# Experts on raw rows, statistics of the attention output by ScalarE

## The diff under test

The experts' matmuls take the uncentered, unscaled rows. The centering is multiplied into the expert weights once (a second matmul in the preparation), and the factor 1/sqrt(var + eps) into the gates of the experts, but not into those of the bias, which therefore gets a gate set of its own and a second matmul (`ebq`). The scaled copy `xT`, its turn back and its copy out are gone. DVE's gates have three PSUM banks where they had two, and the turned gates share the bank of the other turn. ScalarE's four affine parts stand at four places of its step. In `softmax_apply` the sum of each row comes from DVE's addition, and the squares about the mean from a ScalarE pass; GpSimd scales the weights that ScalarE scaled.

```diff
+        @block.gpsimd
+        def _(pool):
+            nc.gpsimd.memset(part, -1.0 / CH).then_inc(s.part, 1)
+            pool.wait_ge(s.part, 1)
+
+            def step(k, u):
+                i, two, _, _ = chunk(k, u, 2)
+                if live(i):
+                    if after(i, 2):
+                        pool.wait_ge(s.z, i - 1)
+                    nc.gpsimd.tensor_tensor(zw[two], m.work[:, cols(pair_of(k, u, 2)[0], P)],
+                                            r.fq[:, cols(i, 1)].to_broadcast([P, P]), ALU.mult).then_inc(s.zw, 1)
+                i, _, _, _ = chunk(k, u, 0)
+                if live(i):
+                    pool.wait_ge(s.y, i + 1)
+                    nc.gpsimd.tensor_tensor(r.nmean[:, cols(i, 1)], total[:, cols(i, 1)], part, ALU.mult).then_inc(s.mean, 1)
+            steps(pool, 4, step)
...
-                    dve.wait_ge(s.z, i + 1)
-                    nc.vector.tensor_tensor(m.Y[:, cols(i)], m.Y[:, cols(i)], zP[two][:, :], ALU.add).then_inc(s.y, 1)
-                i, _, _, _ = chunk(k, u, 0)
-                if live(i):
-                    dve.wait_ge(s.y, i + 1)
-                    nc.vector.bn_stats(r.st[:, cols(i, 6)], m.Y[:, cols(i)])
-            steps(dve, 4, step)
+                i, two, _, _ = chunk(k, u, 0)
+                dve.wait_ge(s.z, i + 1)
+                nc.vector.scalar_tensor_tensor(m.Y[:, cols(i)], zP[two][:, :], 1.0, m.Y[:, cols(i)], ALU.mult, ALU.add,
+                                               accum_out=total[:, cols(i, 1)]).then_inc(s.y, 1)
+            steps(dve, 0, step)
+
+        @block.scalar
+        def _(act):
+            def step(k, u):
+                i, two, _, _ = chunk(k, u, 0)
+                act.wait_ge(s.mean, i + 1)
+                if after(i, 2):
+                    act.wait_ge(s.sq, i - 1)
+                nc.scalar.activation(sqP[two][:, :], m.Y[:, cols(i)], ACT.Square, bias=r.nmean[:, cols(i, 1)],
+                                     accum_out=r.m2[:, cols(i, 1)]).then_inc(s.sq, 1)
+            steps(act, 0, step)
+            act.wait_ge(s.sq, NCH)
...
-                                         xs[two][h * C:(h + 1) * C, :]).then_inc(dupd[four], 16)
+                                         xst[four][h * C:(h + 1) * C, :]).then_inc(dupd[four], 16)
...
-                    nc.gpsimd.tensor_tensor(e3(gate), e3(gate), spread(rec, E), ALU.mult).then_inc(s.g, 1)
+                    nc.gpsimd.tensor_tensor(
+                        gates[:, n:3 * n].rearrange("p (c g e) -> p c g e", c=2, e=E),
+                        e3(gate).unsqueeze(1).to_broadcast([P, 2, G, E]),
+                        rec.unsqueeze(1).unsqueeze(3).to_broadcast([P, 2, G, E]), ALU.mult).then_inc(s.g, 1)
                     pool.wait_ge(s.g, SPLITS * pair + 3)
+                    nc.gpsimd.tensor_tensor(e3(gates[:, 0:n]), e3(gates[:, n:2 * n]), spread(factor, E),
+                                            ALU.mult).then_inc(s.g, 1)
+                    pool.wait_ge(s.g, SPLITS * pair + 4)
                     if after(i, 2):
                         pool.wait_ge(s.gtp, 2 * pair)
-                    nc.gpsimd.tensor_tensor(part(0, 3), copies(gate, 3), zeros(3), ALU.add).then_inc(s.g, 1)
-                    pool.wait_ge(s.g, SPLITS * pair + 4)
-                    nc.gpsimd.tensor_tensor(f3(r1), f3(gate), part(0, 1)[:, :, 0, :], ALU.subtract).then_inc(s.g, 1)
-                    nc.gpsimd.tensor_tensor(part(1, 3), copies(gate, 3), part(0, 3), ALU.subtract).then_inc(s.g, 1)
-                    pool.wait_ge(s.g, SPLITS * pair + 6)
-                    nc.gpsimd.tensor_tensor(part(2, 2), copies(r1, 2), part(1, 2), ALU.subtract).then_inc(s.g, 1)
+                    nc.gpsimd.tensor_tensor(part(0, 3), copies(gates, 3), zeros(3), ALU.add).then_inc(s.g, 1)
+                    pool.wait_ge(s.g, SPLITS * pair + 5)
+                    nc.gpsimd.tensor_tensor(copies(rest, 2), copies(gates, 2), part(0, 2), ALU.subtract).then_inc(s.g, 1)
+                    nc.gpsimd.tensor_tensor(part(1, 3), copies(gates, 3), part(0, 3), ALU.subtract).then_inc(s.g, 1)
+                    pool.wait_ge(s.g, SPLITS * pair + 7)
+                    nc.gpsimd.tensor_tensor(part(2, 2), copies(rest, 2), part(1, 2), ALU.subtract).then_inc(s.g, 1)
...
             def step(k, u):
                 gates_out(k, u, ND)
-                i, two, _, _ = chunk(k, u, 5)
-                if live(i):
-                    act.wait_ge(s.xsp, i + 1)
+                affine(k, u, 0)
+                i, two, _, _ = chunk(k, u, 6)
+                if live(i):
+                    norm.square(act, i)
+                i, two, four, pair = chunk(k, u, 7)
+                if live(i):
+                    act.wait_ge(s.gn, i + 1)
+                    if after(i, SIDES):
+                        act.wait_ge(s.cen, i - SIDES + 1)
+                        act.wait_ge((s.xb0, s.xb1)[two], 16 * (pair - 1))
+                        act.wait_ge(*dup_done(k, u, 7 - SIDES))
+                    nc.scalar.copy(xst[four], turnP[:, :]).then_inc(s.te, 1)
+                gates_out(k, u, ND + 1)
+                i, two, _, _ = chunk(k, u, 2)
+                if live(i):
+                    act.wait_ge(s.gtp, i + 1)
                     if after(i, 2):
-                        act.wait_ge(*dup_done(k, u, 3))
-                    nc.scalar.copy(xs[two], turnP[:, :]).then_inc(s.xs, 1)
-                gates_out(k, u, ND + 1)
+                        act.wait_ge(s.mo, NU // 2 * (i - 1))
+                    nc.scalar.copy(gT[two], gtP[:, :]).then_inc(s.gt, 1)
+                affine(k, u, 1)
+                i, two, four, pair = chunk(k, u, 6)
+                if live(i):
+                    norm.rstd(act, i, two, four, (s.g, SPLITS * (pair - 2) + 4))
+                affine(k, u, 2)
+                affine(k, u, 3)
...
+                    if q >= 3 or after(i, 1):
+                        pe.wait_ge(s.xgd, ND * i + q - 2)
+                    nc.tensor.matmul(gbD[q % 3][:, :], sel[:, q * P:(q + 1) * P], gT[two], start=True,
...
             def step(k, u):
-                i, two, _, _ = chunk(k, u, 5)
-                if live(i):
-                    pe.wait_ge(s.norm, i + 1)
-                    if isinstance(i, int) and i + 1 < NCH:
-                        pe.wait_ge(s.te, i + 2)
-                    elif not isinstance(i, int):
-                        pe.wait_ge(s.te, i + 2)
-                    for t in range(T):
-                        mm = nc.tensor.transpose(turnP[:, t * P:(t + 1) * P], side.xT[two][:, t * P:(t + 1) * P], m.w("I"))
-                    mm.then_inc(s.xsp, 1)
-                gates_dve(k, u, 1, 2)
+                gates_dve(k, u, 1, 3)
+                i, _, four, _ = chunk(k, u, 6)
+                if live(i):
+                    pe.wait_ge(s.xa, i + 1)
+                    norm.center(pe, i, xst[four])
                 gates_pool(k, u, 1, ND + 1)
-                i, two, _, _ = chunk(k, u, 6)
-                if live(i):
-                    pe.wait_ge(s.xa, i + 1)
-                    norm.center(pe, i, xst[two])
-                gates_dve(k, u, 1, 3)
                 i, two, _, _ = chunk(k, u, 7)
                 if live(i):
-                    pe.wait_ge(s.t, i + 1)
-                    if after(i, 2):
-                        pe.wait_ge(s.xs, i - 1)
+                    pe.wait_ge(s.t, 4 * (i + 1))
+                    if after(i, 6):
+                        pe.wait_ge(s.gt, i - 5)
+                    elif i >= 1:
+                        pe.wait_ge(s.te, i)
                     for t in range(T):
                         mm = nc.tensor.transpose(turnP[:, t * P:(t + 1) * P], tst[two][:, t * P:(t + 1) * P], m.w("I"))
                     mm.then_inc(s.gn, 1)
+                gates_dve(k, u, 1, 4)
+                gates_dve(k, u, 1, 5)
                 i, two, _, _ = chunk(k, u, 1)
                 if live(i):
                     if after(i, 1):
                         pe.wait_ge(s.x2, i)
                     nc.tensor.matmul(moP[:, :], ebp, gT[two], start=True, stop=False, skip_group_check=True)
+                    nc.tensor.matmul(moP[:, :], ebq, gT[two], start=False, stop=False, skip_group_check=True)
                 i, _, _, pair = chunk(k, u, 2)
                 if live(i):
                     pe.wait_ge(s.g, SPLITS * (pair + 1))
+                    if not isinstance(i, int):
+                        pe.wait_ge(s.te, i + 6)
+                    else:
+                        pe.wait_ge(s.te, min(i + 6, NCH))
                     c = (u + 2) % 2 * T * P
                     for t in range(T):
                         mm = nc.tensor.transpose(gtP[:, t * P:(t + 1) * P], g3[:, c + t * P:c + (t + 1) * P], idb)
                     mm.then_inc(s.gtp, 1)
                 multiply(k, u, 0)
-                gates_dve(k, u, 1, 4)
-                gates_dve(k, u, 1, 5)
                 multiply(k, u, 1)
                 gates_dve(k, u, 2, 0)
                 gates_dve(k, u, 2, 1)
```

(173 more changed lines are left out.)

57 lines of the change are left out of this document (24 added, 33 removed).

## What the kernel has to compute

```python
xs = xs + Z                                  # attention output added
x_gn = _group_norm(xs.transpose(0, 2, 1), gn_weight, gn_bias)
...
t = t + _L0_ffn_ref(_ln_t(t), ...)           # _ln_t: (v - mean) / sqrt(var + eps) over 64 channels
...
router_probs = jax.nn.softmax(x @ router_w + router_b, axis=-1)
top_p, top_i = jax.lax.top_k(router_probs, K)            # 8 experts, K = 2
top_p = top_p / jnp.sum(top_p, axis=-1, keepdims=True)
expert_out = jnp.einsum('bnd,edc->bnec', x, expert_w) + expert_b
gathered = jnp.take_along_axis(expert_out, top_i[..., None], axis=2)
return jnp.einsum('bnk,bnkc->bnc', top_p, gathered)
```

## Baseline

| | before |
|---|---|
| time, median of 3 (lowest, highest) | 850.93 us (850.44, 852.27) |
| profiled execution, its time and its span | 851.57 us, 849.7 us |
| PE busy / weight loads busy | 731.1 us / 410.9 us |
| DVE busy | 683.4 us |
| ScalarE busy | 505.9 us |
| GpSimd busy | 414.1 us |
| mean granted TensorE clock | 0.928 |

### Profiler output for the unedited kernel

One profiled execution on the slowest core, in us unless ns is written; L12 is line 12 of the kernel. 1 busy time (PEld: TensorE's weight loads), 2 busy tenths in 40 slices (PEclk: granted clock), 3 DMA queues, 4 the chain that ended last, 5 costly groups with the idle time before them and its releaser, 6 DMA issues. The chain is left out here.

```text
span 849.7 us, 17837 instructions
## 1 busy us (share of the span) xinstructions
PE 731.1 (86%) x4266; PEld 410.9 (48%) x4266; DVE 683.4 (80%) x1937; ACT 505.9 (60%) x1116; POOL 414.1 (49%) x823
## 2 busy tenths in 40 slices
PE   6999994883489999999999997899996899986980
PEld 3666663222444334334334322677773455545870
DVE  4999996794358888989898875677775699987998
ACT  2666662234777787887787621366663255555990
POOL 3555550001256656666656662566551366660380
PEclk9999997895669999999999999799997899998995
DMA  4222110002344444444444320221210344430009
GB/s 140 72 67 74 62 38 1 1 0 99 113 125 111 115 123 111 113 123 111 112 123 109 88 51 25 88 76 74 76 61 1 141 171 173 176 133 0 1 24 373
DMA packets 40672, 78.00 MB, mean 92 GB/s; under 512 B 5424, under 2 KB 5552, under 8 KB 40496
## 3 DMA queue, kind: packets, MB, share of 16 engines
q1 hardware_dynamic: 40624, 77.46, 29.0%
HBM read 18.71 MB, written 16.78 MB: 42 GB/s over the span
## 5 line engine op out<-in xcount | busy, mean ns | idle before, releaser
L999 DVE TENSOR_TENSOR YA<-PS,YA 128x512 f32<-128x512 f32 x192 | 129.0, 675 | 13.1 <-PE PS L896 12.0
L916 PE MATMUL PS<-YA 128*64 128x512 f32 x512 | 138.4, 619 | 0.2 <-DVE YA L999 0.2
L791 POOL TENSOR_TENSOR YA<-YA 128x512 f32<-128x512 f32 x64 | 81.8, 1299 | 88.9 <-ACT YA L832 88.3
L874 ACT ACTIVATE YA<-YA,small 64x256 f32 (+1 forms) x128 | 106.9, 835 | 4.1 <-issue 1.5
L317 POOL TENSOR_TENSOR YA<-YA 128x512 f32<-128x512 f32 x64 | 66.8, 1044 | 58.6 <-DVE YA L304 31.1
L271 DVE BATCH_NORM_STATS2 YA<-PS 128x6 f32<-128x64 f32 x512 | 73.2, 216 | 25.4 <-PE PS L263 25.4
L800 POOL TENSOR_TENSOR YA<-YA 128x512 f32<-128x512 f32 x32 | 40.8, 1275 | 98.0 <-ACT YA L853 97.1
L896 PE MATMUL PS<-YA 128*128 128x512 bf16 x192 | 68.9, 389 | 9.0 <-DVE YA L999 7.6
L414 PE MATMUL PS<-YA,W 128*128 128x512 f32 (+1 forms) x128 | 67.2, 607 | 0.0
L308 ACT ACTIVATE YA<-YA,W 128x8 f32<-128x8 f32 x64 | 19.3, 301 | 73.2 <-POOL YA L291 73.2
L832 ACT COPY YA<-PS 128x512 f32<-128x512 f32 x64 | 37.5, 585 | 38.0 <-PE PS L916 35.3
(11 more groups left out here) (199 smaller groups left out, 1790.3 us busy)
## 6 DMA issues: line engine op xcount, KB each, us to landing
X<-YA SPq DMA_DIRECT2D x64, 256.0 KB, 2.3
YA<-YA SPq DMA_DIRECT2D x128, 128.0 KB, 2.4
X<-x_dram SPq DMA_DIRECT2D x32, 256.0 KB, 2.8
YA<-x_dram SPq DMA_DIRECT2D x32, 256.0 KB, 2.8
YA<-X SPq DMA_DIRECT2D x32, 256.0 KB, 2.3
x_scratch<-YA SPq DMA_DIRECT2D x32, 256.0 KB, 2.2
out_dram<-X SPq DMA_DIRECT2D x16, 512.0 KB, 5.0
W<-wpk_dram SPq DMA_DIRECT2D x1, 1032.0 KB, 6.3
```

The costliest lines, as they stand in the source:

```text
L791: nc.gpsimd.tensor_tensor(xg[q], xg[q], dup[four][q % 2], ALU.mult).then_inc(s.xgp, 1)
L874: ins = nc.scalar.activation(tst[two][odd * C:(odd + 1) * C, :].rearrange("p (r h c) -> p c r h", h=2, c=C)[:, :, :, h], Yr[q, cols(a, C), ...
L916: mm = nc.tensor.matmul(moP[h * C:(h + 1) * C, :], mw("WE")[:, e * C:(e + 1) * C], xg[2 * e + h], start=False, stop=(e == E // 2 - 1), ski ...
L999: nc.vector.tensor_tensor(xg[q], gbP[q % 2][:, :], dup[four][q % 2], ALU.mult).then_inc(s.xgd, 1)
```

## Forecast, written ahead of the run

The prediction took DVE to pace the attention's last pass and PE to be nearly full in the experts' stage. It summed -6 (pass), -21 (experts' stage) and +2 (against) to 826 us, range 814 to 840.

## Timing with the edit

The edit hardly moved the run time (+0.27%).

| | before | after |
|---|---|---|
| time, median (lowest to highest), 16 runs each | 850.89 us (849.08 to 852.41) | 853.31 us (851.03 to 855.22) |
| ratio, 95% interval | | 1.0027 (1.0016 to 1.0037) |
| span of the profiled execution | 849.7 us | 853.3 us |
| PE / DVE busy | 731.1 / 683.4 us | 707.5 / 671.9 us |
| ScalarE / GpSimd busy | 505.9 / 414.1 us | 506.7 / 447.9 us |

What follows compares the result with a forecast made beforehand.

Steps and rivals of the forecast that it cites:

- the four transposes: Experts' stage: four fp32 transposes a chunk leave PE, 14.5 us for 22 chunks, 0.66 us a chunk.
- what PE saves: Experts' stage: transposes gone, less a second bias matmul of at most 0.38 us, net 0.3 to 0.45 us a chunk.
- a third bank for DVE's gates: Experts' stage: takes back part of PE's short stalls waiting for DVE's weighting, another 0.2 to 0.4 us.
- the gate chain: Experts' stage: GpSimd's gate chain gets longer, about 1 us more a pair, counted against the change.
- The filling of the pipeline: Start of the experts' stage: filling loses one dependent round trip; nothing was counted for it.
- The strongest way to the other side: Experts' stage: late reciprocal, then GpSimd's chain, stall gate transposes and PE; 0.3 us a chunk more, 861 us; slower 0.06.
- the term of 6 us: Attention's last pass: statistics moved to ScalarE, about 1.0 us a chunk instead of 1.19, 6 us over 32 chunks.
- the preparation: Ahead of the pipeline: the weight fold adds DVE preparation, about 1 to 2 us on the path.
- the dropped scaling: Experts' stage: one DVE scaling a chunk goes, 0.67 us.

## Review

### Why the prediction was wrong

**Where it acts, and the work removed: right, but not what sets the time.** The prediction took PE to be the limit of the experts' stage and the four transposes (0.66 us a chunk) to be on its path, and put what PE saves, net of the second bias matmul, at 0.3 to 0.45 us a chunk. PE's work did shrink, by more than that: it was busy 140.9 us in 16 chunks before and 130.7 after, 8.81 and 8.17 us a chunk. With ScalarE's exponential of the second-best logit moved ahead in its step and GpSimd's weightings cut to a quarter of their columns PE was full again at 8.04 us a chunk, against 9.12 before. But of the change as made a chunk was expected to take 8.4 us and took 9.49. With that exponential moved alone DVE was fuller than PE (131.7 against 127.6 us in 139.7), so PE was no longer the limit. The 0.2 to 0.4 us a chunk that a third bank for DVE's gates was to give did not come: PE waited 6.5 us in 200 for DVE's weightings before and 6.6 after.

**The step that failed: that the order of the change costs nothing but the gate chain.** The sum took 0.65 us a chunk off the experts' stage, 21 us in all, from what PE does and which buffers it has, and had no term for where ScalarE's and DVE's instructions now stand in their steps. In the middle of the stage a chunk took 0.37 us more instead (9.49 against 9.12). The main cause of the outcome is one small instruction there, the exponential of the second-best logit, 0.21 us every second chunk. Before, it stood ahead of the affine parts, and DVE's waits in the same 200 us hold none for it. The change put it behind them, at the end of ScalarE's step, and DVE's step has three weightings and the logits behind the reciprocal that needs it. DVE then waited 19.5 us for it in 200 us of the stage, 1.8 us in every second step. Moving that exponential alone back, ahead of the copy of the turned gates and the last three affine parts, brought the kernel from 853.3 to 832.1 us, 2.2% under the kernel before, and the wait was gone.

That these 832 us lie near the forecast of 826 is partly luck. In that kernel a chunk took 8.73 us, 0.39 less than before and not 0.65, and the first stage gained little. The filling of the pipeline, which the prediction counted at nothing, gave 7.6 us: from the start of the stage to the first finished chunk it took 49.5 us instead of 57.1.

**The strongest way to the other side: the right place in the step, the wrong link.** It had the reciprocal late and GpSimd's gate chain after it stall the gate transposes, 0.3 us a chunk, 861 us. The loss of 0.37 us a chunk in the middle of the stage is of that size. The reciprocal was late, yet PE waited only 0.2 us in 200 for GpSimd's last gate part; it waited 19.5 us for the logits that the next centering needs. With the exponential early GpSimd's chain does show: PE waits for it 3.2 us in 180.

**The first stage: the term of 6 us was mis-sized.** It expected the additions of the last attention pass 1.0 us apart instead of 1.19, as DVE was full there. DVE was relieved (busy 6.1 us in 10), but at full clock the additions came 1.17 us apart, which is under 1 us for the 32 chunks; from the first addition to the last the pass took 37.4 us after and 37.3 before. With the old statistics put back the kernel took 856.9 us instead of 853.3, but of these 3.6 us only 0.7 were there at the start of the next stage, and a further 1.0 was lost in two steps of it in which PE's granted clock fell for a moment (0.58 in 328 to 332 us). So the pass is not shown to be worth more than 0.7. What holds the pass at 1.17 us was not tested. The first candidate is the matmul itself, as PE was busy 92% of the pass before (24.15 of 26.19 us) and 94% after (25.20 of 26.85). The other is the turn through GpSimd, which scales the weights of a later chunk only after it has made the mean of this one.

**The filling and the preparation: wrong in sign, a small term.** The sum had 2 us more, for GpSimd's longer gate chain and for the preparation, and nothing for the filling. The preparation on DVE did end 1.0 us later (203.3 against 202.3 us), but it was not on the path: DVE then stood idle for the first squares in both kernels, and its first sum began at 209.6 us after and at 209.8 before. The first chunk of the experts came out 4.2 us sooner. Why the pipeline fills faster was not tested.

**What the sum left out altogether: DVE's instructions get longer when GpSimd works.** The routing instructions that take two operands from SBUF are 128 x 128. Alone they take 0.28 to 0.29 us; where one meets a GpSimd instruction it ends about 0.15 us after that one ends, up to 1.25 us in all. The fourteen routing instructions of a pair of chunks, by their means, take 5.9 us before and 6.7 us after the change (0.4 us a chunk more), so 0.4 of the 0.67 us of the dropped scaling was lost again there, and DVE's whole busy time a chunk did not fall (8.10 before, 8.17 after). With the exponential early they take 6.8 us, and with GpSimd's weightings cut to a quarter as well 4.7 us, 1.0 a chunk less; DVE's busy time a chunk fell by as much (8.23 to 7.28), and the kernel from 832.1 to 812.4 us (part of that may be GpSimd's own shorter step). The Trainium skill, "SBUF — State Buffer", section "Who interferes with whom", says that a DVE instruction with two SBUF inputs and a GpSimd instruction that reads SBUF contend for a shared pair of ports, that whoever comes first holds it for the whole instruction, and that a DVE instruction with at most one SBUF input doesn't contend, outside its 2-port modes. The traces agree: the instructions with two SBUF inputs ended just behind GpSimd's, the weightings with one input from PSUM stayed at 0.67 to 0.69 us, and the reductions at 0.27 to 0.29. One instruction with a single SBUF input did get longer, the 128 x 16 addition ahead of the reciprocal: it took 0.17 us in the kernel after, where it began 0.04 us ahead of a GpSimd instruction of 0.46 us, and 0.44 us with the exponential early, where it began 0.04 us behind one of 0.45 us. Whether it ran in a 2-port mode no run here shows.

### What to carry to other kernels

When a change takes work off the full engine, go through the order of the engines that are not full: for each wait, ask what stands ahead of the signal in the signalling engine's step, and what now stands behind the waiting instruction. A 0.2 us instruction at the end of a step can close a loop through three engines; put it right where its input is ready, ahead of the long work that nobody waits for. And price DVE instructions with two SBUF operands by what GpSimd does at that moment, not by their size.

### What was not expected of the hardware

A 128 x 128 DVE instruction with both operands in SBUF took 0.28 us alone and 0.92 to 1.25 us beside a GpSimd instruction of 1.3 to 1.4 us, ending 0.14 to 0.16 us behind it. A 128 x 16 addition of a constant took 0.17 us where it began 0.04 us ahead of a GpSimd instruction, and 0.44 us where it began 0.04 us behind one. Kernels with the same first stage reached the next one at 195.9 to 198.2 us, with PE's granted clock rising from 0.50 to 1.00 at different moments of the pass (its mean in 155 to 160 us was 0.71 to 1.00). ScalarE's square with a row sum is two instructions in the trace, 0.69 us and a read of the accumulator of 0.19 us; on DVE that read takes 0.08 us.
